# A fused low-rank MLP in float32: the products of the first seven-product pair, its splits and the gathers in another order

## What was changed

In each fast pair `lora` of unit 0 moves between the gate and the up half of unit 1, and P1 goes ahead of `lora` of unit 1 and of P7; in the first fast pair P7 goes behind P2. The lists of ScalarE and VectorE are reordered to go with it: in the first fast pair the splits of the forms and of the input sums come later. The gathers ahead of a pair take a new order, and in the down stage the gather of the down B rows waits for a finished tile. The first down tile begins with the products of the high part of its activations, and takes the low part behind its third chunk.

```diff
--- before.py
+++ after.py
@@ -440,9 +440,8 @@
                 for q in range(q0, q1):
                     gather(a_dn_raw[m % 2][:, q, :], a_dn_rows, m, TILE_SEQS + 1 + q).then_inc(a_dn_landed[m % 2], 16)
 
-            def two_of_a(pr, t, half):
-
-                q0, q1 = 2 * half, 2 * half + 2
+            def next_a(pr, t, q0=0, q1=TILE_SEQS):
+
                 if pr < PAIRS:
                     gather_a(pr, t, q0, q1)
                 else:
@@ -455,20 +454,22 @@
                 gather_a(1, 1)
                 for t in range(2):
                     gather_b(0, 2, t)
-                for t in range(2):
-                    gather_b(1, 0, t)
-                    two_of_a(2, 0, t)
+                gathers_ahead(0)
+
+            def gathers_ahead(pr):
+
+                next_a(pr + 2, 0)
+                gather_b(pr + 1, 0, 0)
+                next_a(pr + 2, 1, 0, 2)
+                gather_b(pr + 1, 0, 1)
+                next_a(pr + 2, 1, 2, TILE_SEQS)
 
             def pair(pr):
-                for t in range(2):
-                    gather_b(pr, 1, t)
-                    two_of_a(pr + 1, 1, t)
-                for t in range(2):
-                    gather_b(pr, 2, t)
+                for s in range(1, NS):
+                    for t in range(2):
+                        gather_b(pr, s, t)
                 if pr + 1 < PAIRS:
-                    for t in range(2):
-                        gather_b(pr + 1, 0, t)
-                        two_of_a(pr + 2, 0, t)
+                    gathers_ahead(pr)
 
             def gather_b_dn(m):
                 reached(pool, b_dn_ready, m - 1)
@@ -491,6 +492,7 @@
             gather_b_dn(0)
             for m in range(2, TILES):
                 gather_a_dn(m)
+                pool.wait_ge(down_done, m - 1)
                 gather_b_dn(m - 1)
                 gather_mix(m - 1)
             gather_b_dn(TILES - 1)
@@ -564,7 +566,7 @@
             def split_down(c0, c1):
                 for c in range(c0, c1):
                     sc.wait_ge(wd_landed[c], 16)
-                    sc.wait_ge(p1_done, 2 * FAST)
+                    sc.wait_ge(p7_done, 2 * FAST)
                     if c >= 6:
                         sc.wait_ge(xT_used[0], PAIRS)
                     if c >= 9:
@@ -605,25 +607,30 @@
 
             def fast_pair(pr, first=False, last=False):
                 silu(pr - 1, 4)
-                if first:
-                    split_forms(2, 4)
-                split_s(pr)
+                if not first:
+                    split_s(pr)
                 split_b(pr, 0, 0)
                 split_t(pr, 0)
                 silu(pr - 1, 5)
                 split_b(pr, 0, 1)
+                silu(pr, 0)
                 split_t(pr, 1)
-                silu(pr, 0)
+                if first:
+                    split_forms(2, 4)
+                copy_p1(pr)
                 split_b(pr, 1, 0)
+                silu(pr, 1)
                 if first:
+                    split_s(pr)
                     split_forms(4, 6)
-                copy_p7(pr)
-                silu(pr, 1)
-                copy_p1(pr)
-                if first:
+                    silu(pr, 2)
+                    copy_p7(pr)
                     split_forms(6, 8)
-                split_b(pr, 1, 1)
-                silu(pr, 2)
+                    split_b(pr, 1, 1)
+                else:
+                    copy_p7(pr)
+                    split_b(pr, 1, 1)
+                    silu(pr, 2)
                 if not last:
                     split_x(pr + 1, 0)
                 split_b(pr, 2, 0)
@@ -907,28 +914,40 @@
 
             def fast_pair(pr, first=False, last=False):
                 gating(pr - 1, 4)
+                if not first:
+                    split_s(pr)
+                    mask_t(pr, 0)
+                    split_t(pr, 0)
+                    split_b(pr, 0, 0)
+                else:
+                    split_b(pr, 0, 0)
+                    mask_t(pr, 0)
+                    split_t(pr, 0)
+                gating(pr - 1, 5)
+                mask_t(pr, 1)
+                gate(pr, 0)
+                split_t(pr, 1)
+                turn(pr, 0)
+                split_b(pr, 0, 1)
                 if first:
                     split_forms(2, 4)
-                split_s(pr)
-                mask_t(pr, 0)
-                split_t(pr, 0)
-                split_b(pr, 0, 0)
-                gating(pr - 1, 5)
-                mask_t(pr, 1)
-                split_t(pr, 1)
-                split_b(pr, 0, 1)
-                gating(pr, 0)
                 split_b(pr, 1, 0)
                 if first:
-                    split_forms(4, 6)
+                    split_s(pr)
                 gating(pr, 1)
                 if first:
-                    split_forms(6, 8)
-                split_b(pr, 1, 1)
+                    split_forms(4, 6)
+                else:
+                    split_b(pr, 1, 1)
                 gate(pr, 2)
                 add_u3(pr, 0)
-                turn(pr, 2)
+                if not first:
+                    turn(pr, 2)
                 add_u3(pr, 1)
+                if first:
+                    turn(pr, 2)
+                    split_forms(6, 8)
+                    split_b(pr, 1, 1)
                 if not last:
                     split_x(pr + 1, 0)
                 add_u7(pr, 0)
@@ -1204,20 +1223,23 @@
                     base(pr, k)
                     lora(pr, k - 1)
 
-            def fast_pair(pr, final=False):
-                base(pr, 0)
-                lora(pr - 1, 5)
-                base(pr, 1, final=final)
-                lora(pr, 0)
+            def p7(pr):
                 pe.wait_ge(s_ready, pr - PLAIN + 1)
                 pe.wait_ge(act_ready, NU * pr)
                 for i, m in enumerate(MATRICES):
                     pe.wait_ge(w_ready, GU_PIECES + 3 + i)
                     product(ps[m][2][:, :], s_hi[1], s_lo[1], 0, "t3", m, True).then_inc(p7_done, 1)
-                lora(pr, 1)
+
+            def fast_pair(pr, first=False, final=False):
+                base(pr, 0)
+                lora(pr - 1, 5)
+                base(pr, 1, final=final, between=lambda: lora(pr, 0))
                 pe.wait_ge(act_ready, NU * pr + 1)
                 for m in MATRICES:
                     product(ps[m][0][:, :], xT_hi[0], xT_lo[0], 0, "b11", m, True).then_inc(p1_done, 1)
+                lora(pr, 1)
+                if not first:
+                    p7(pr)
                 pe.wait_ge(b_ready[0], NS * pr + 2)
                 for i, m in enumerate(MATRICES):
                     pe.wait_ge(p1_copied, fast(pr, i))
@@ -1262,8 +1286,8 @@
             base(0, 5, ramp=True)
             lora(0, 4)
             pair(1)
-            for pr in range(2, PAIRS - 1):
-                fast_pair(pr)
+            for pr in range(PLAIN, PAIRS - 1):
+                fast_pair(pr, first=pr == PLAIN)
             fast_pair(PAIRS - 1, final=True)
             lora(PAIRS - 1, 5)
 
@@ -1343,11 +1367,30 @@
                 for i, (half, cols, _) in enumerate(last_halves()):
                     mix_half(m, half, cols, i)
 
+            def first_chunks(c1):
+                for c in range(c1):
+                    pe.wait_ge(w_ready, DN_FIRST + c + 1)
+                    for part in range(2):
+                        for half in range(2):
+                            at = half * HALF
+                            pe.matmul(ps_down[0][half][:, 0:HALF], actT_hi[0][:, c, :], wd[:, c, part, at:at + HALF],
+                                      start=(c == 0 and part == 0), stop=False)
+                pe.wait_ge(actT_ready, 1)
+                for c in range(c1):
+                    for half in range(2):
+                        at = half * HALF
+                        pe.matmul(ps_down[0][half][:, 0:HALF], actT_lo[0][:, c, :], wd[:, c, 0, at:at + HALF],
+                                  start=False, stop=False)
+
             def down(m, e, first=False):
                 pe.wait_ge(a_dn_ready, m + 1)
-                pe.wait_ge(actT_ready, m + 1)
-                reached(pe, h_ready, 2 * (m - 1))
-                down_chunks(m, e, 0, 3)
+                if first:
+                    pe.wait_ge(actT_hi_ready, 1)
+                    first_chunks(3)
+                else:
+                    pe.wait_ge(actT_ready, m + 1)
+                    reached(pe, h_ready, 2 * (m - 1))
+                    down_chunks(m, e, 0, 3)
                 if not first:
                     down_lora(m - 1, 1 - e)
                 down_chunks(m, e, 3, 7)

```

## The computation

```python
t    = einsum('bri,bni->bnr', A[idx], x)              # low-rank, for gate and up
gate = x @ W_gate.T + 0.5 * einsum('bor,bnr->bno', B_gate[idx], t_gate)
up   = x @ W_up.T   + 0.5 * einsum('bor,bnr->bno', B_up[idx],   t_up)
act  = silu(gate) * up                                # F = 1376
h    = x + act @ W_down.T + low_rank_down(act)
out  = h + einsum('bct,bcd->bdt', h, W_mix[cond])     # 32 x 32 per sequence
```

## Baseline

| | |
|---|---|
| time, median of 3 | 457.86 us (457.74 to 457.99) |
| profiled execution, its own time / its span | 458.07 us / 456.3 us |
| busy: TensorE, VectorE, ScalarE, GpSimd | 438.6, 337.2, 212.0, 222.4 us |
| chain that ended last, by engine | TensorE 83%, VectorE 8%, DMA 3%, ScalarE 2% |
| mean granted TensorE clock | 0.993 |
| one matmul of a block product to the next, full clock / half clock | 0.23 / 0.43 us |
| ScalarE: copy of one P1 bank, high part of one 128x1024 B | 0.58, 1.05 us |
| VectorE: one sum of banks (U3), one turn of 128x512 | 0.70, 0.70 us |

### One profiled run, no edit

How to read it: one execution, slowest core, us unless ns; L and a number is a source line. 1 busy time by engine, 2 the same in 40 slices (tenths; PEclk the granted TensorE clock), 3 DMA queues, 4 the chain that set the end, 5 groups by cost and what they waited for, 6 DMA issues and landing times.

```text
span 456.3 us, 6952 instructions
## 1 busy us (share of the span) xinstructions
PE 438.6 (96%) x2465; PEld 394.3 (86%) x2465; DVE 337.2 (74%) x621; ACT 212.0 (46%) x396; POOL 222.4 (49%) x212
## 2 busy tenths in 40 slices
PE   4999999986999999999999999899999999999997
PEld 4978888865898898898888888799999999999996
DVE  5679698786885885885875975986766676676665
ACT  6656334437346246345444444835434545433441
POOL 2673752251253353452551561487776566666210
PEclk9999999997999999999999999999999999999999
DMA  7956763373377357465465569968756676566621
GB/s 265 380 187 169 208 172 95 91 186 99 108 192 207 90 172 209 101 209 155 128 207 131 141 183 365 243 167 241 204 181 192 190 216 199 177 175 173 172 86 46
DMA packets 93426, 81.11 MB, mean 178 GB/s; under 512 B 50928, under 2 KB 75888, under 8 KB 93392
## 3 DMA queue, kind: packets, MB, share of 16 engines
q1 hardware_dynamic: 80304, 43.60, 33.7%
q0 software_dynamic: 12800, 36.98, 27.4%
q10 hardware_dynamic: 288, 0.10, 0.1%
HBM read 65.18 MB, written 15.47 MB: 177 GB/s over the span
## 4 chain that ended last, share of the span: by engine, by line
PE 83%; DVE 8%; DMA 3%; ACT 2%; issue 2%; POOL 1%; SPq 0%; DVEq 0%; ACTq 0%
PE bank L1278 27%; PE bank L1174 8%; PE bank L1175 8%; PE bank L1176 8%; PE bank L1129 7%; PE bank L1130 6%; PE bank L1131 6%; PE bank L1196 3%; PE bank L1197 3%; DMA b_raw<-in_b_rows,rows 3%; PE bank L1308 2%; PE bank L1288 2%; DVE wd L758 2%; DVE b_gu L762 1%; POOL a_raw L425 1%
## 5 line engine op out<-in xcount | busy, mean ns | idle before, releaser
L1278 PE MATMUL bank<-wd,actT_hi 128*128 128x288 f32 x660 | 114.2, 295 | 1.7 <-DVE actT_lo L758 1.7
L425 POOL DMA_INDIRECT b_raw<-in_b_rows,rows x48 | 48.5, 1011 | 126.3 <-DVE b_gu L762 122.3
L1278 PEld LDWEIGHTS bank<-wd,actT_hi 128*128 128x128 f32 x660 | 97.2, 188 | 3.5 <-issue 2.3
L425 POOL DMA_INDIRECT a_raw<-in_a_gu_rows,rows x64 | 66.2, 1035 | 26.2 <-issue 19.2
L425 POOL DMA_INDIRECT a_dn_raw<-in_a_dn_rows,rows x64 | 68.2, 1066 | 19.5 <-issue 19.5
L762 DVE SCALAR_TENSOR_TENSOR b_gu<-b_raw,low_rows,b_gu 128x1024 fp32r<-128x1024 f32 (+1 forms) x48 | 55.9, 1165 | 22.1 <-ACT b_gu L503 22.1
L1278 PE MATMUL bank<-wd,actT_lo 128*128 128x288 f32 (+1 forms) x330 | 70.7, 296 | 0.0
L503 ACT ACTIVATE b_gu<-b_raw 128x1024 fp32r<-128x1024 f32 (+1 forms) x48 | 46.2, 963 | 15.8 <-DMA b_raw<-in_b_rows,rows 14.6
L1278 PEld LDWEIGHTS bank<-wd,actT_lo 128*128 128x128 f32 (+1 forms) x330 | 52.9, 188 | 0.0
L585 ACT ACTIVATE act<-bank 128x512 f32<-128x512 f32 (+1 forms) x48 | 26.2, 547 | 42.2 <-PE bank L1197 42.2
L867 DVE TENSOR_TENSOR act<-act,bank 128x512 f32<-128x512 f32 (+1 forms) x48 | 30.1, 628 | 10.2 <-PE bank L1197 7.6
(11 more groups left out here) (173 smaller groups left out, 1000.7 us busy)
## 6 DMA issues: line engine op xcount, KB each, us to landing
actT_raw<-actT_dram SPq DMA_DIRECT2D x16, 640.0 KB
actT_dram<-staging SPq DMA_DIRECT2D x64, 128.0 KB, 3.0
x_sb<-in_x SPq DMA_DIRECT2D x16, 256.0 KB, 3.8
xT_raw<-in_xT SPq DMA_DIRECT2D x15, 256.0 KB, 3.1
out<-out_sb SPq DMA_DIRECT2D x15, 256.0 KB, 2.0
actT_dram<-staging SPq DMA_DIRECT2D x32, 88.0 KB
wd_raw<-in_w_down SPq DMA_DIRECT2D x10, 256.0 KB, 7.2
gu_landing<-in_w_gate SPq DMA_DIRECT2D x8, 256.0 KB, 6.2
```

What stands on the lines that cost most here:

```text
L425: return pool.indirect_dma_start(dst, None, src, bass.IndirectOffsetOnAxis(ap=rows[:, tile, col:col + 1], axis=0))
L1278: last = pe.matmul(ps_down[e][half][:, 0:HALF], a[e][0:n, c, :], wd[0:n, c, part, at:at + HALF], start=(c == 0 and i == 0), stop=(c == NC ...
```

## Timing with the edit

Slower: a run takes 0.67% more time than it did.

The changed kernel takes 460.52 us (median of 12 runs, 459.26 to 463.73) against 457.93 us (12 runs, 456.38 to 459.39): ratio 1.0067, 95% interval 1.0046 to 1.0089. It is slower, by about 2.6 us.

A forecast was written before the change was run, and what follows sets the result against it. TensorE was taken to bound the kernel almost everywhere. New waits of 5.8 us against 5.5 left the time near 457.9 us with another clock drop, 455.3 without; predicted 457.2 us, range 454.6 to 459.6.

The forecast's parts named there:

- the gathers change nothing: Between and inside the fast pairs and in the down stage: the new order of gathers has no effect on the time.
- the later fast pairs, having no wait, get none: Fast pairs after the first: TensorE has no wait there and, by a count of their lists, gets none.
- 0.5 us of slack at P2: Later fast pairs, at the second block product: the count of the lists leaves 0.5 us before TensorE would wait.
- the two new waits in the first fast pair (pair 2): First fast pair: TensorE waits 2.3 us at P2 for P1's copy and B's parts, 3.5 us at P4 for VectorE.
- as held likelier: At the 3.5 us wait ahead of P4: another clock drop, somewhat likelier than none, keeps the time near 457.9 us.
- the new waits about equal the old ones: First fast pair: new waits of 5.8 us against 5.5, so the sum hangs on the clock.
- what a fall of the clock costs: First fast pair: a second half-speed stretch costs 2.6 us; without another drop the time falls by 2.4 us to 455.3.
- The strongest way to slower: First fast pair: the 2.3 us wait at P2 drops the clock too, 2.6 us more, 460.3 us; slower overall had chance 0.23.
- the early start of the first down tile: Down stage: the first tile starts 1.4 us earlier, but VectorE sets tile 1's start, where it comes back; gain 0.

## Review

### Why the prediction was wrong

The forecast was 457.2 us, in 454.6 to 459.6; the kernel took 460.52, against 457.93 before.

**The step that failed: "the gathers change nothing", and with it that the later fast pairs, having no wait, get none.** Late landings of gathered B rows are the main cause of the 2.6 us. The new order of gathers puts all four A gathers of one tile ahead of the first B row block of the next pair, and two more ahead of the second, four more in all than before. Each gather in front delays the issue by 1.25 us. The B of the second tile was issued 4.8 us into its pair instead of 0.2, ScalarE waited 3.4 us for it, and the silu that the first block product (P1) needs stood behind it in ScalarE's list. TensorE so got a wait of 0.3 to 0.7 us in each of the four pairs 3 to 6, and they went from 132.2 to 135.5 us in the profiles. With the old gathers and everything else changed, the kernel took 458.29 us, ratio 1.0010 (0.9990 to 1.0029), and those pairs 132.4; with the new gathers alone in the old kernel it took 461.25, ratio 1.0071 (1.0051 to 1.0091), as slow as the whole. There the late B was that of the next section, and the second block product (P2) waited for it. The prediction counted the lists of work (0.5 us of slack at P2), gave no reason for putting the gathers at nothing, and did not set the new issue times against the times at which ScalarE reaches each B. In the changed kernel with that one B gathered ahead of the two A gathers just before it, ScalarE's wait for it was gone, those pairs took 133.6 us and the kernel 458.85. With the silu alone put ahead of the late B in ScalarE's list the pairs took 133.2 us and the kernel 459.36.

**The clock is not the cause.** The mean granted clock of every run is on record. A half-speed stretch of 3.4 us takes an estimated 0.0037 off it, so 0.995 or 0.996 leaves room for one such stretch in the whole run, and 0.991 to 0.993 for two. Median us (number of runs) by that clock; the changed kernel's runs were taken beside twelve of before with a median of 457.93, the others beside those of the first row, whose median is 457.62:

| kernel | 0.995, 0.996 | 0.991 to 0.993 | 0.988, 0.989 |
|---|---|---|---|
| before | 457.23 (18) | 458.16 (13) | |
| as changed | 459.94 (7) | 461.72 (3) | 462.86 (2) |
| changed, gathers of before | 457.62 (6) | 458.63 (4) | |
| before, new gathers alone | 459.92 (3) | 461.48 (6) | 463.06 (1) |

With room for one stretch, the changed kernel is 2.7 us slower than before, the old kernel with the new gathers 2.7, and the changed kernel with the old gathers 0.4.

**Right: the two new waits in the first fast pair (pair 2).** Worked out as 2.3 us ahead of the second block product (P2) and 3.5 us ahead of the fourth (P4), measured as 2.31 and 3.43. The clock fell 0.6 us behind the wait at P4, as held likelier. That the new waits about equal the old ones (5.8 us against 5.5) also holds: with each half-clock matmul counted 0.20 us shorter, pair 2 takes an estimated 39.4 us, to 0.1, in all seven profiles, of before, of the changed kernel and of the five variants.

**Mis-sized: what a fall of the clock costs.** The prediction took 2.4 to 2.6 us for a stretch, from one execution of the kernel before in which half speed lasted 6.8 us, 5.4 of them in work. Every stretch behind the new waits lasted 3.4 us and cost an estimated 1.5 to 1.6 us. And the long stretch is no fixed part of the kernel before: 18 of its 31 runs with a clock on record have 0.995 or 0.996, room for one of 3.4 us. So in most executions less than 2.4 us was there to be won back. This did not decide the outcome: with the gathers of before the kernel's 458.29 us lie inside the range that was forecast.

**The strongest way to slower: near the measured time, but not its cause.** It said that the clock falls at the 2.3 us wait ahead of P2 as well, for 460.3 us. In the profile of the changed kernel it did not: pair 2 took 40.99 us. In the profiles of the four variants that keep this pair's order it did, and pair 2 took 42.5 to 42.6 us, 1.5 to 1.6 more. But the change with the old gathers has both falls in its profile and still measures like the kernel before, and of the changed kernel's twelve runs seven had room for one stretch only and are 2.7 us slower than before all the same. That 460.3 is near 460.52 is luck.

**Right in the mechanism, short in the size: the early start of the first down tile.** The prediction said that its 1.4 us come back at tile 1, since VectorE sets the start of that tile: gain 0. The waits of 1.42 and 0.24 us became one of 1.90, and where no late B came between, tile 1 starts 44.84 us after the start of pair 7, against 44.82 before (in the profile of the changed kernel itself it is 45.89, by a wait of 0.8 us for a B that landed late in that execution). Missed was what one wait does that two do not: the clock fell behind it, and the rest of the down stage took 151.8 instead of 150.6 us. With the old start alone put back that part took 150.7 us and the clock did not fall, while the time, 460.32 us, shows no difference beyond its spread. The further wait put into the gathers of the down stage gave TensorE no wait that is listed; it was not tried alone.

The Trainium skill, "TensorE: Matmul & The Clock Gate", section "What's actually happening", gives the clock two levels, 1.2 and 2.4 GHz. The windows agree: 0.50 and 1.00 inside a stretch, values between only where it begins or ends.

### What to carry to other kernels

A reordering of gathers on an engine that is not the bottleneck is a change of arrival times: for each buffer, set its new issue time plus a measured landing against the moment at which the consumer's list reaches it, and look at what stands behind that consumer in its in-order list. "No wait before" says only that there was slack, not how much. A wait costs more than is listed for it, here 0.81 us for 0.55. And moving waits together can cost more than their sum, when two short ones that left the clock alone become one behind which it falls; that was seen in the traces (150.7 us against 151.8 for the same stretch) and was too small to show in the times. Last, the clock's part in one profiled execution is not the kernel's: before a forecast rests on it, look at the mean clocks of all the runs.

### What the runs showed of the hardware that was not expected

After the wait of 2.31 us ahead of the second block product the clock fell in four of five profiles of kernels with that wait, in one of them inside the wait and in three within 1.3 us after work had begun again; after the wait of 1.9 us ahead of down tile 1 it fell in three of four, 0.6 to 1.4 us after work had begun again (151.7 to 151.8 us for the rest of the down stage, and 150.9 where it did not). After waits of 1.4 us ahead of down tile 0 it fell in none of three. The same list of work so ends in different times from one execution to the next: the changed kernel spread over 459.26 to 463.73 us, with mean clocks of 0.989 to 0.996.
